# A pair's routing, places and scatter moved into the step behind it, steps unrolled, and the first six row tiles interleaved with the last attention steps

## The diff under test

1. A pair's routing is finished in the step behind it: choose, ranks, places and second statistics of pair s-1 are done in step s. Its scatter is issued at the start of POOL's step s+1; that of pair 5 at the end of step 6. Step 9 is gone.
2. The steps are written out; there is no register loop over them.
3. PE order in a step: keys/values of the third tile, then `project(s-1)`, key-value products, and then the queries (in other PSUM banks). In the last full step, 7, the queries stay ahead of the projection.
4. The early plan is made at the start of step 7, from `seen` alone. The plans have fewer VectorE operations (rounding in rows instead of tiles; first and last rows handled in one operation).
5. Tiles 0 to 5 (`AHEAD = 6`) are written into steps 7 and 8. Of their stores, tile 0 goes before the scatter of pair 6, tiles 1 to 3 (`FLOWN = 4`) between the scatters of pairs 6 and 7, and tiles 4 and 5 behind that of pair 7.
6. PE's warm-up matmuls of 512 columns in that stretch: 10+5+8+8 before; 6+6+3+6+9+12 after. The `experts_lo` work of steps 1 and 2 is divided 3/4 and 1/4 instead of in halves.

```diff
 def run_steps(eng, step):
...
-            with eng.Fori(1, NP // 2 - 1) as i:
-                step(i * 2 + 1, 1, i + 2)
-                step(i * 2 + 2, 0, i + 2)
+            for s in range(3, NP - 1):
+                step(s, s % 2, (s + 3) // 2)
             step(NP - 1, 1, NP // 2 + 1, nxt=False)
             step(NP, 0, NP // 2 + 1, nxt=False, now=False)
-            step(NP + 1, 1, NP // 2 + 2, nxt=False, now=False, prev=False)
# POOL, step
+                if old and nxt:
+                    scatter(s - 2, a)
...
+                if prev and now:
+                    pool.wait_ge(S["onehot_ready"], s)
...                                            # seen + onehot of pair s-1
+                    if s == NP - 2:
+                        scatter(s - 1, n)
+                    if not now:
+                        tile(0, 0, 0)
+                        scatter(s - 2, a)
+                        for j in range(1, FLOWN):
+                            tile(j, j, 0)
+                        scatter(s - 1, n)
+                        for j in range(FLOWN, AHEAD):
+                            tile(j, j, 0)
# DVE, step
+                if now and not nxt:
+                    token_scores(s, a, (0,))
+                    plan_ends(EARLY, -HALF_ROWS, const("round"), total_early, 1)
...
+                if now and not nxt:
+                    plan_jumps(const("base"))
+                    plan_rows(EARLY, 1)
+                    plan_early_offsets()
+                    token_scores(s, a, (1,))
+                    plan_weights(EARLY, 0, 1)
+                    token_scores(s, a, (2,))
+                    plan_early_ends()
...
+                if prev and not now:
+                    out_rows_of(0, 0, 0)
+                    places(s - 2, a)
+                    second_rstd_shift(s - 2, a)
+                    turned_lo(1)
+                    attention_lo(s - 1, n)
+                    out_rows_of(1, 0, 1)
+                    turned_lo(2)
+                    turned_lo(3)
                 if prev:
+                    residual(s - 1, n, turn)
...
+                if prev and not now:
+                    out_rows_of(2, 0, 2)
+                if prev:
+                    choose(s - 1, n)
...
                 if prev and not now:
+                    second_stats(s - 1, n)
+                    out_rows_of(3, 0, 3)
+                    turned_lo(4)
+                    places(s - 1, n)
+                    second_rstd_shift(s - 1, n)
+                    turned_lo(5)
...
+                if prev and nxt:
+                    places(s - 1, n)
...
+                if prev and not now:
+                    plan_ends(TILES - EARLY, HALF_ROWS, late_round[:, :], total_late, 2)
+                    out_rows_of(4, 0, 4)
+                    turned_lo(6)
+                    plan_jumps(begin[:, :])
+                    plan_rows(TILES - EARLY, 2)
+                    plan_late_offsets()
+                    out_rows_of(5, 0, 5)
+                    turned_lo(7)
# PE, step
+            def totals_ahead(b):
+                nc.tensor.matmul(total_early, ones[:, :], seen[b][:, :], start=True, stop=True).then_inc(S["total_done"], 1)
...
+                if now and not nxt:
+                    pe.wait_ge(S["seen_ready"], s - 1)
...
+                    totals_ahead(n)
                 if now and not (isinstance(s, int) and s == 0):
                     keys_values(s, a, 0, b3, b4)
+                    if not nxt:
+                        pe.wait_ge(S["place_ready"], s - 1)
+                        keys_values(s, a, 1, b2, b7)
...
+                        expert(0)                  # step 8
...
+                if prev and not now:
+                    flipped(2)
+                    expert(1)
+                    flipped(3)
+                if now and not nxt:
+                    queries(s, a, 0, b3)
+                    queries(s, a, 1, b4)
+                if prev:
+                    project(s - 1, n, now)
                 if now:
...                                            # key-value products
+                    if nxt:
+                        queries(s, a, 0, b5)
+                        queries(s, a, 1, b6)
+                    else:
+                        flipped(0)
+                        flipped(1)
...
                     token_flip(s + 1, n)
+                if prev and nxt:
+                    ranks(s - 1, n)
```

More of the change, by code:

```diff
@@ L51 @@
 for _name, _width in (("ident", P), ("mask", HALVES + HALVES // HD), ("tie", 3 * E), ("ids", 2 * 3), ("start", E), ("before", P),
-                      ("upto", E * E), ("tile", TILES), ("rows", TILES), ("base", E), ("lane", 1)):
+                      ("upto", E * E), ("rows", TILES), ("round", E), ("base", E), ("lane", 1)):
     CONSTS[_name] = (_at, _at + _width)
@@ L347, in _, with scatter @@
             pool.wait_ge(S["rank_consts"], 1)
+            def scatter(p, b):
+                pool.wait_ge(S["pos_ready"], p + 1)
+                pool.wait_ge(S["shift2_ready"], p + 1)
+                pool.wait_ge(S["id_ready"], p + 1)
+                if not isinstance(p, int):
+                    pool.nop(nofuse=True)
+                for t in range(TT):
+                    pool.indirect_dma_start(sorted_rows, bass.IndirectOffsetOnAxis(ap=pos[b][:, t:t + 1], axis=0),
+                                            row[b][:, t, :], None, bounds_check=E * REGION - 1, oob_is_err=False
+                                            ).then_inc(scattered[b], 16)
@@ L497, in step @@
                     nc.scalar.activation(h[n][:, :], conv_flat[:, 0:TT * C], ACT.Copy).then_inc(S["h_ready"], 1)
+                if now and not nxt:
+                    keys_values_all(s, a, (0,))
+                if old and nxt:
+                    second_std(s - 2, a)
                 if prev:
                     attention_hi(s - 1, n)
[L500 to L507, removed]
+                if now and not nxt:
+                    keys_values_all(s, a, (1, 2))
+                elif now:
                     if not (isinstance(s, int) and s == 0):
@@ L530, in step @@
                     experts_hi(0, 1)
-                if prev and not now:
[L532 to L537, removed]
+                if now and not nxt:
+                    normal(0, 0)
+                    normal(1, 0)
+                    turned_hi(0)
+                    turned_hi(1)
+                    normal(2, 0)
+                    normal(3, 0)
+                    second_std(s - 1, n)
@@ L603, in divide, with token_scores @@
                 ins.then_inc(S["att_ready"], 1)
-            def token_scores(s, a):
+            def token_scores(s, a, tiles=range(TT)):
                 dve.wait_ge(S["gate_out_ready"], 1)
-                for t, (keys, _) in enumerate(kv_banks):
+                for t in tiles:
+                    keys = kv_banks[t][0]
                     dve.wait_ge(S["kv_ready"], TT * s + t + 1)
@@ L670, in each, with plan_ends @@
                 return v.rearrange("p (n a) -> p n a", a=1).to_broadcast([P, n, m])
-            def plan_ends(n, begins, half, total, turn):
+            def plan_ends(n, shift, from_round, total, turn):
                 dve.wait_ge(S["total_done"], turn)
-                link(nc.vector.tensor_scalar_add(last_row[:, :], total, -float(P)))
-                link(nc.vector.tensor_tensor(count[:, :], total, begins, ALU.subtract))
-                link(nc.vector.tensor_scalar(part[:, :], count[:, :], 1.0 / P, half, ALU.mult, ALU.add))
-                link(nc.vector.tensor_scalar(tiles[:, :], part[:, :], ROUND, ROUND, ALU.add, ALU.subtract))
-                link(nc.vector.tensor_tensor(upto[:, :, :], over(tiles[:, :], E, E), const("upto").rearrange("p (e f) -> p e f", f=E), ALU.mult))
-                link(nc.vector.tensor_reduce(ends[:, :], upto[:, :, :], AX_X, ALU.add))
-                nc.vector.tensor_tensor(past[:, 0:n, :], over(ends[:, :], n, E), each(const("tile")[:, 0:n], n, E), ALU.is_le)
-                link(nc.vector.tensor_tensor(starts[:, :], ends[:, :], tiles[:, :], ALU.subtract))
@@ new lines, in plan_ends @@
+                nc.vector.tensor_scalar_add(edge_row[:, 1, :], total, -float(P))
+                link(nc.vector.scalar_tensor_tensor(upto[:, :, :], over(rounded[:, :], E, E), -ROUND_ROWS,
+                                                    const("upto").rearrange("p (e f) -> p e f", f=E), ALU.add, ALU.mult))
+                link(nc.vector.tensor_reduce(bounds[:, 1:], upto[:, :, :], AX_X, ALU.add))
+                nc.vector.tensor_tensor(past[:, 0:n, :], over(bounds[:, 1:], n, E), each(const("rows")[:, 0:n], n, E), ALU.is_le)
@@ L727, in plan_late_skips, with experts_lo @@
+                link(nc.vector.tensor_tensor(twice[:, :], row_at[:, :], r_off[:, EARLY:TILES], ALU.subtract))
                 link(nc.vector.tensor_scalar(skip[:, EARLY:TILES], twice[:, :], const("lane"), float(BIG), ALU.is_gt, ALU.mult))
-            def experts_lo(k, part):
```

(107 more changed lines are left out.)

316 lines of the change are left out of this document (139 added, 177 removed).

## The program it belongs to

```python
# x (16, 750, 256) float32
h = two_levels_of_wavelet_lowpass(x)                 # 8 taps, stride 2, twice -> (16, 192, 256)

# attention with linear kernel, 32 heads of 8 channels
q, k, v = split(relu(layernorm(h) @ qkv_weight.T))
vk   = einsum('bnhe,bnhd->bhed', pad_ones(v), k)
vkq  = einsum('bhed,bnhd->bnhe', vk, q)
h    = h + (vkq[..., :8] / (vkq[..., 8:] + 1e-15)) @ proj_weight.T + proj_bias

# each token goes to the one of 8 experts with the highest score
z      = layernorm(h)
chosen = argmax(z @ gate_w.T, axis=-1)
out    = h + z + z @ expert_w[chosen].T              # 3072 tokens
```

## Baseline

| what | value |
|---|---|
| time, median of 3 runs (lowest to highest) | 194.93 us (194.35 to 195.09) |
| the profiled execution: own time / span | 194.75 us / 192.5 us |
| PE busy | 170.9 us (89%) |
| PEld busy | 144.6 us (75%) |
| DVE busy | 125.9 us (65%) |
| POOL busy | 92.4 us (48%) |
| ACT busy | 86.8 us (45%) |
| POOL scatters (L374), x24 | 24.8 us, 1034 ns each |
| POOL stores (L406), x31 | 30.2 us, 973 ns each |
| granted TensorE clock, mean | 0.965 |

### Profiler output for the unedited kernel

One profiled execution on the slowest core, in us unless ns is written; L12 is line 12 of the kernel. 1 busy time (PEld: TensorE's weight loads), 2 busy tenths in 40 slices (PEclk: granted clock), 3 DMA queues, 4 the chain that ended last, 5 costly groups with the idle time before them and its releaser, 6 DMA issues.

```text
span 192.5 us, 5521 instructions
## 1 busy us (share of the span) xinstructions
PE 170.9 (89%) x1940; PEld 144.6 (75%) x1943; DVE 125.9 (65%) x464; ACT 86.8 (45%) x181; POOL 92.4 (48%) x146
## 2 busy tenths in 40 slices
PE   7889989999999999999999998999996899899300
PEld 3449767997997997997996997985755789798200
DVE  0085259569879649738839828768999977787300
ACT  3063557752721822823722731711535468796000
POOL 8244198022156146146137128142167777777780
PEclk9999999999999999999999999999999789999955
DMA  5999999902702911911001002001634577673210
GB/s 113 368 385 380 425 372 305 301 26 63 267 33 78 298 42 65 309 41 55 0 17 65 0 0 83 3 28 59 186 119 111 171 214 225 198 211 122 80 49 0
DMA packets 22555, 28.24 MB, mean 147 GB/s; under 512 B 2239, under 2 KB 20487, under 8 KB 22280
## 3 DMA queue, kind: packets, MB, share of 16 engines
q1 hardware_dynamic: 19896, 21.65, 36.0%
q0 software_dynamic: 2640, 6.34, 8.8%
HBM read 20.59 MB, written 8.31 MB: 150 GB/s over the span
## 4 chain that ended last, share of the span: by engine, by line
PE 65%; DVE 14%; DMA 5%; issue 5%; ACT 3%; POOL 3%; POOLq 1%; SPq 1%; DVEq 0%; ACTq 0%
PE ps L936 38%; PE ps L893 9%; PE ps L1118 4%; DMA xb<-sorted_rows 3%; PE ps L974 3%; POOL out_dram L406 3%; PE ps L992 2%; DMA wqkg<-in_wqkgT_dram 2%; DVE xb L859 2%; PE ps L1088 2%; DVE stats L563 2%; DVE xT_lo L851 1%; PE ps L1016 1%; PE ps L1115 1%; PE ps L1150 1%
## 5 line engine op out<-in xcount | busy, mean ns | idle before, releaser
L374 POOL DMA_INDIRECT sorted_rows<-row,pos x24 | 24.8, 1034 | 40.9 <-DVE pos L653 25.3
L406 POOL DMA_INDIRECT out_dram<-xb,token x31 | 30.2, 973 | 9.7 <-issue 7.3
L936 PE MATMUL ps<-wqkg_hi,xT_hi 128*128 128x264 f32 (+1 forms) x96 | 28.6, 298 | 0.4 <-DVE xT_lo L817 0.4
L936 PE MATMUL ps<-wqkg_lo,xT_hi 128*128 128x264 f32 (+1 forms) x96 | 27.1, 282 | 0.0
L936 PE MATMUL ps<-wqkg_hi,xT_lo 128*128 128x264 f32 (+1 forms) x96 | 27.1, 282 | 0.0
L388 POOL TENSOR_TENSOR hb<-h,bias_bc 128x256 f32<-128x256 f32 x24 | 17.0, 741 | 17.2 <-DVE row L618 9.4
L936 PE MATMUL ps<-wexp_hi,xT_hi 128*128 x62 | 20.7, 334 | 1.8 <-DVE xb L859 1.4
L936 PEld LDWEIGHTS ps<-wqkg_hi,xT_hi 128*128 128x128 f32 x96 | 18.1, 188 | 3.0 <-issue 3.0
L547 ACT ACTIVATE sxn<-xb 128x256 f32<-128x256 f32 x31 | 18.4, 594 | 3.3 <-DMA xb<-sorted_rows 3.2
L893 PE MATMUL ps<-xb,filt 128*32 128x256 f32 x320 | 19.5, 382 | 0.0
L936 PEld LDWEIGHTS ps<-wqkg_lo,xT_hi 128*128 128x128 f32 x96 | 18.1, 189 | 0.0
(11 more groups left out here) (160 smaller groups left out, 425.1 us busy)
## 6 DMA issues: line engine op xcount, KB each, us to landing
xb<-in_x_dram SPq DMA_DIRECT2D x16, 640.0 KB, 6.5
xb<-sorted_rows SPq DMA_DIRECT2D x31, 129.5 KB, 2.8
xb<-in_x_dram SPq DMA_DIRECT2D x8, 256.0 KB, 4.3
wexp<-in_wexpT_dram SPq DMA_DIRECT2D x2, 1024.0 KB, 9.7
sorted_rows<-zero_row SPq DMA_DIRECT2D x1, 1036.0 KB, 12.5
wqkg<-in_wqkgT_dram SPq DMA_DIRECT2D x2, 388.0 KB, 4.1
out_dram<-xb,token POOLq DMA_INDIRECT x31, 3.3
sorted_rows<-row,pos POOLq DMA_INDIRECT x24
```

What stands on the lines that cost most here:

```text
L374: pool.indirect_dma_start(sorted_rows, bass.IndirectOffsetOnAxis(ap=pos[a][:, t:t + 1], axis=0), row[a][:, t, :], None, bounds_check=E * R ...
L406: pool.indirect_dma_start(out_rows, bass.IndirectOffsetOnAxis(ap=token[u][:, 0:1], axis=0), y[u], None, bounds_check=NTOK - 1, oob_is_err= ...
L936: ins = nc.tensor.matmul(o, lhsT[l](k), rhs[r](k), start=i == 0, stop=i == len(terms) - 1)
```

## Timing with the edit

Run time went up by 0.77%.

The changed kernel takes 196.59 us (median of 20 runs, 195.55 to 198.84), against 194.84 us before in runs beside it. The ratio is 1.0077, with a 95% interval of 1.005 to 1.0105: slower by about 1.5 us. The profiled execution took 195.70 us, with a span of 193.9 us. One of these 20 runs (198.84 us), and one of the four with a single store ahead of the scatter further down (199.47 us), were over 1.5% above the fastest of their kernel: the medians count them, the ratios do not.

A forecast was written before the change was run, and what follows sets the result against it. PE, busy without a gap, was taken as the limit to about 118 us, POOL's queue at the end. Saving 5.1 us, minus 1.3 and 0.5, nets 3.3: 194.9 - 3.3 = 191.6 us, range 189.3 to 193.8.

The forecast's parts named there:

- In the steady steps nothing.: Steady steps: PE's work is reordered and none taken away, so no change in time was expected there.
- Pair 7's scatter 1.3 us later.: Tail: VectorE serves four tiles before pair 7's places, so that scatter was put 1.3 us later than 144.29 us.
- 4 x 1.29 = 5.1 us less, minus 0.5.: Tail: four stores ahead of pair 7's scatter save 5.1 us; POOL may wait 0.5 us for tile 11.
- some 6 us earlier: Tail: the early tiles' row offsets, written at 130.13 us before, were to come some 6 us earlier.
- near 135 us: Tail: POOL's first store was to be issued near 135 us instead of 148.
- The way to slower: Steps: PE waits for serial choose, ranks, places; 4.2 us, half the tail's gain lost, 197.5 us; slower by over 0.5%: 0.10.

## Review

### Why the prediction was wrong

The forecast was 191.6 us; the kernel took 196.6. The direction was wrong: it became slower by 0.8% instead of faster. The forecast added up two terms: the last scatter 1.3 us later, and the stretch from it to the last store 4.6 us shorter. Measured in the profiles, they are 3.83 us later and 2.46 us shorter. The first is off by 2.5 us and the second by 2.1 us, so two steps of the forecast failed, and about equally.

**The main cause.** The end of this kernel is a queue of GpSimd, which issues scatters and stores 1.28 us apart. The change does put four of the 31 final stores ahead of the last scatter (pair 7's), but that scatter itself starts 3.83 us later (148.12 instead of 144.29 us), and half of what the four stores save is given back in new gaps of GpSimd. About half of the delay is one side effect: the split of the expert weights into a high and a low part was done in steps 0 to 2, where it had been hidden; with projection, choice and ranks pulled into the same step it was no longer. ScalarE's copy of h stood behind the high parts (a wait of TensorE of 0.70 us), and these behind GpSimd's additions to weights that had just been loaded (2.22 us); VectorE's 1.89 us of low parts stood ahead of residual and choice. With that split alone moved into later steps the kernel took 193.8 us and the scatter started 1.91 us earlier. With tiles 9 and 10 alone finished ahead of what waits for tile 11's rows it took 194.8 us. With both, 193.0 us, 0.85% faster than the kernel before: these two were the losses that turned a gain into a loss. They account for 1.9 of the 2.5 us and 1.5 of the 2.1 us by which the two terms were off; the rest was not tried by itself.

**"In the steady steps nothing."** This is the first step that failed. The work of PE is the same there, as forecast, and steps 3 to 5 take 14.98 us instead of 14.91. But steps 1 and 2 are not steady steps; they carry the expert weights, and they took 16.20 and 15.54 us instead of 14.82 and 14.92. The diff said that this work was divided anew (3/4 ahead of the residual), and the row of 95 to 110 us that stood for everything up to 118 us could not show it.

**"Pair 7's scatter 1.3 us later."** It was 3.83 us later: +1.47 us up to the start of step 6 (-0.75 ahead of step 1, +2.00 in steps 1 and 2, +0.22 in 3 to 5), +0.81 in step 6, +0.75 in step 7, +0.80 in step 8. Only the last was foreseen (as 1.3). In step 6 TensorE waited 1.11 us for the low part of pair 7's tokens; VectorE had the second statistics of pair 5 (1.04 and 0.31 us) and its places ahead of it, so that pair 5's scatter could go early. The choice of pair 5, on VectorE too and ahead of the same low part, took 1.88 us beside GpSimd's addition instead of 1.03 us alone; that is 0.85 us, and the wait is 0.73 us longer than before (1.11 instead of 0.38). Both were read from the traces; neither was tried or separated.

**"4 x 1.29 = 5.1 us less, minus 0.5."** This is the second step that failed: each store moved ahead of the scatter was taken to shorten the end by a full interval. From that scatter to the last store it was 2.46 us less. With three of the four stores put back behind the scatter, that stretch grew by 0.90 us and not by 3.84: in the changed kernel GpSimd overtakes the tiles. The larger gap (1.93 us, ahead of tile 8's store) comes from a queue: ScalarE's next instruction waits 2.93 us for tile 11's rows (which need the late scatter) and holds back tile 10's copy behind it; VectorE waits 2.50 us for that copy with tile 8's output rows behind it. Undoing that order, with eight of the warm-up matmuls there left out, gave 1.47 us of this stretch. The smaller gap (1.13 us, ahead of tile 6's) was gone in a kernel without the 36 warm-up matmuls behind the last projection, which lost more behind it. Before the change the widest gap between stores was 0.55 us. The forecast asked when tile 11 would be ready, and not who waits for it with older tiles in hand.

**The early plan "some 6 us earlier", the first store "near 135 us".** The row offsets were written at 126.51 us instead of 130.13, 3.6 us earlier; counted from the start of step 7 it is 5.9 us. The store came at 137.69. The size was right within the step, and the step was late.

**The way to slower: "choice, ranks and places form a serial chain, 0.7 us in each of six steps".** The time of this way, 197.5 us, was near, but that is luck: the mechanism was another in the main. A recorded wait of TensorE for the choice stands only in step 1 (0.21 us), where the low parts of the expert weights are in the same chain. With these parts moved out of it, steps 1 to 5 took 14.94 to 15.00 us instead of 14.82 to 14.92, about 0.1 us more each, and step 6 alone some 0.8 us more.

**The warm-up matmuls**, of which the change has 11 more in the tail, were not named in the forecast. Without the 36 that stand behind the last projection the kernel took 198.0 us in four runs (196.3 to 198.7), with a clock of 0.84 and 0.71 in two stretches of 10 us where it had been 1.00.

### What to carry to other kernels

When an engine's queue is the limit of the tail, work moved ahead of the last dependence pays only as far as the stages behind can keep that queue full; count the gaps too. An instruction that waits for late data must not stand ahead of one that finishes older data, on any engine that feeds the queue. And when a chain is pulled into an earlier step, look at the first steps by themselves: one-off work that was hidden in them may now stand ahead of the chain.

### What the runs showed of the hardware

VectorE's small instructions with two inputs in SBUF took longer while GpSimd added. Choice of pair 5 in step 6 of the changed kernel, beside GpSimd's addition of the bias (one line from GpSimd's timeline, then VectorE's):

```profile
115.38 2.12 POOL L373 TENSOR_TENSOR hb<-h,bias_bc 128x256 f32<-128x256 f32 x3 [1.19 <-DVE row L655]
```

```profile
115.66 0.17 DVE L673 TENSOR_REDUCE smax<-score 128x3 f32<-128x24 f32 x1
115.86 0.30 DVE L675 TENSOR_TENSOR key<-score,smax 128x24 f32<-128x24 f32 x1
116.19 0.66 DVE L677 TENSOR_TENSOR key<-key,consts 128x24 f32<-128x24 f32 x1
116.88 0.18 DVE L679 TENSOR_REDUCE kmax<-key 128x3 f32<-128x24 f32 x1
117.10 0.44 DVE L681 TENSOR_TENSOR onehot<-key,kmax 128x24 bf16<-128x24 f32 x1
```

The three with two inputs in SBUF took 0.30, 0.66 and 0.44 us, the two reductions, with one input, 0.17 and 0.18. With GpSimd idle, in step 7, all five take 0.17 to 0.18 us. The Trainium skill, "SBUF — State Buffer", section "SBUF: two separate sides", says that a VectorE instruction with two SBUF inputs and a GpSimd instruction that reads SBUF lock each other out for a whole instruction. The trace agrees in that only the three with two such inputs are longer; a lock itself is not seen in it. Before the change, the choice of each pair stood where GpSimd did no arithmetic, and in its eight places the same three instructions took 0.18 us each. Beside GpSimd the choice takes 1.88 us (115.66 to 117.54), alone 1.03 (131.62 to 132.65).

In one execution the granted clock was at its lower level from 122 to 125 us, behind a wait of TensorE of 1.11 us, and that cost 1.5 us; in another, with the same wait at the same place, it stayed at 1.00. The wait for h in step 1 varies too: 0.42, 0.70, 0.77 and 2.00 us in four profiles of kernels that split the expert weights early, and none in a fifth, whose step 1 began 1.3 us later. ScalarE's wait for GpSimd's additions to these weights varies with it (1.96, 2.22, 2.31 and 3.53 us, and 1.53 us in the fifth). With the split moved, two profiles show no such wait. That the changed kernel's 20 times spread over 3.3 us may come from these two; this was seen in single executions only, and is not shown.
